# The last weighted sums of a graph kernel, made and scattered in groups of four columns

## What was changed

VectorE goes through a chunk in seven groups of four columns (G4 = 4, GROUPS = 7). For each group it weighs, sums row by row with four dependent multiply-adds, finishes the result and signals. GpSimd waits before each four scatters. The wait for the scatters and the store of the buffers moves from SyncE to VectorE, ahead of the write of R and O. SyncE loads the chunk after next as soon as VectorE is through with a chunk. The first two chunks are written out ahead of the loop.

```diff
-        plan("sum2", ld=2 * TURNS * 16, st=TURNS * 16, scan=CHUNKS, ready=CHUNKS, carry=1, patch=32, patched=16)
+        plan("sum2", ld=2 * TURNS * 16, st=TURNS * 16, ready=ALL, carry=1, patch=32, patched=16)
 # SyncE (layer_streams, as printed above, goes)
-            def scattered(i, b):
-                sp.wait_ge(s_ready, before["sum2", "ready"] + 1 + i)
-                sp.wait_ge(s_sc[b], 16 * C * ((i - b) // 2 + 1) if isinstance(i, int) else (i - b) * (8 * C) + 16 * C)
-
-            layer_streams(
-                "sum2", lambda c, b: [(G[:, b, :], chunk(xl2, c, CD)), (XB[:, b, :], chunk(resid[2], c, CD))],
-                lambda c, b: [(chunk(total_g2, c, CD), R[:, b, 0:CD])], scattered)
+            def load_weighted(i, b):
+                for to, of in ((G, xl2), (XB, resid[2])):
+                    sp.dma_start(to[:, b, :], chunk(of, i, CD)).then_inc(s_ld[b], 16)
+
+            def totals(i, it, b, more=True):
+                sp.wait_ge(s_ready, before["sum2", "ready"] + GROUPS * (i + 1))
+                sp.dma_start(chunk(total_g2, i, CD), R[:, b, 0:CD]).then_inc(s_st[b], 16)
+                if more:
+                    load_weighted(i + 2, b)
+
+            for b in range(2):
+                load_weighted(b, b)
+            paired(sp, TURNS - 1, totals)
+            for b in range(2):
+                totals(CHUNKS - 2 + b, TURNS - 1, b, more=False)
+            for b in range(2):
+                sp.wait_ge(s_st[b], before["sum2", "st"] + 16 * TURNS)
+                sp.wait_ge(s_sc[b], 16 * C * TURNS)
             barrier()
 # GpSimd
-                pool.wait_ge(s_ready, before["sum2", "ready"] + 1 + i)
                 for j in range(C):
+                    if j % G4 == 0:
+                        pool.wait_ge(s_ready, before["sum2", "ready"] + GROUPS * i + j // G4 + 1)
                     scatter(O[:, b, j * D:(j + 1) * D], out, dstq[:, i * C + j:i * C + j + 1], N - 1, s_sc[b])
 # VectorE
-            def weighted2(i, it, b):
+            def weighted2(i, it, b, first=False):
                 step.reset()
                 dve.wait_ge(s_ld[b], before["sum2", "ld"] + 32 * (it + 1))
-                at = bass.ds(i * C, C)
-                step(by_parts(cut(G[:, b, :]), cut(G[:, b, :]), over(Eb[:, 0, at], D), ALU.mult))
-                scans(cut(R[:, b, 0:CD]), cut(G[:, b, :]), same[:, at], R[:, 1 - b, CD - D:CD], D).then_inc(s_scan, 1)
-                dve.wait_ge(s_scan, before["sum2", "scan"] + 1 + i)
-                result(R[:, b, 0:CD], O[:, b, 0:CD], XB[:, b, :], C, over(Ec[:, 0, at], D)).then_inc(s_ready, 1)
-
-            paired(dve, TURNS, weighted2)
+                if not first:
+                    dve.wait_ge(s_st[b], before["sum2", "st"] + 16 * it)
+                    dve.wait_ge(s_sc[b], it * (16 * C))
+                step(dve.memset(col(SCR), 0.0))
+                for g in range(GROUPS):
+                    rows_, at = slice(g * G4 * D, (g + 1) * G4 * D), bass.ds(i * C + g * G4, G4)
+                    some = cut(G[:, b, rows_])
+                    step(tt(some, some, over(Eb[:, 0, at], D), ALU.mult))
+                    for j in range(g * G4, (g + 1) * G4):
+                        row_before = R[:, b, (j - 1) * D:j * D] if j else R[:, 1 - b, CD - D:CD]
+                        step(dve.scalar_tensor_tensor(out=R[:, b, j * D:(j + 1) * D], in0=row_before, scalar=same[:, bass.ds(i * C + j, 1)],
+                                                      in1=G[:, b, j * D:(j + 1) * D], op0=ALU.mult, op1=ALU.add))
+                    result(R[:, b, rows_], O[:, b, rows_], XB[:, b, rows_], G4, over(Ec[:, 0, at], D)).then_inc(s_ready, 1)
+
+            for b in range(2):
+                weighted2(b, 0, b, first=True)
+            paired(dve, TURNS, weighted2, start=1)
```

More of the change, by code:

```diff
@@ L503, in _ @@
             barrier()
[L505 to L526, removed]
             def products_out(phase):
```

## The program it belongs to

```python
alpha = p / (z[dst] + 1e-16)
out = jax.ops.segment_sum(xl[src] * alpha[:, :, None], dst, num_segments=n)
out = out.mean(axis=1)          # one head
return out + bias               # and then: x = x + _L3_gnn_ref(h, ...)
```

## The kernel as it stood

| what | before |
|---|---|
| median of 3 runs (lowest to highest) | 6139.09 us (6133.28 to 6147.22) |
| profiled execution, its time / its span | 6139.83 us / 6138.1 us |
| VectorE busy | 4151.6 us (68%) |
| GpSimd busy | 4084.2 us (67%) |
| TensorE busy | 3822.7 us (62%) |
| mean duration of the 392 scatters | 1012 ns |

### Profiler output for the unedited kernel

How to read it: one execution, slowest core, us unless ns; L and a number is a source line. 1 busy time by engine, 2 the same in 40 slices (tenths; PEclk the granted TensorE clock), 3 DMA queues, 4 the chain that set the end, 5 groups by cost and what they waited for, 6 DMA issues and landing times. The chain is left out here.

```text
span 6138.1 us, 78858 instructions
## 1 busy us (share of the span) xinstructions
PE 3822.7 (62%) x19710; PEld 2610.6 (43%) x19710; DVE 4151.6 (68%) x14950; ACT 2328.9 (38%) x6170; POOL 4084.2 (67%) x4026
## 2 busy tenths in 40 slices
PE   2777788888468868886775555477746557670000
PEld 1444455555245545554554444365635433330000
DVE  6999799999654434443444666566579777776554
ACT  0000477777511111112444555322225489890000
POOL 5777777777767767776775777577700177733776
PEclk9999899999755555555555555577769788995555
DMA  1111344333233323333454354233236567752221
GB/s 40 48 48 48 102 156 150 137 110 104 91 82 102 97 81 102 104 91 99 150 158 137 115 157 145 97 102 102 85 121 228 190 125 146 143 132 78 97 99 66
DMA packets 413631, 685.20 MB, mean 112 GB/s; under 512 B 283685, under 2 KB 290444, under 8 KB 407978
## 3 DMA queue, kind: packets, MB, share of 16 engines
q1 hardware_dynamic: 282410, 542.14, 25.0%
q0 software_dynamic: 130944, 140.05, 12.8%
HBM read 310.94 MB, written 373.78 MB: 112 GB/s over the span
## 5 line engine op out<-in xcount | busy, mean ns | idle before, releaser
L714 POOL DMA_INDIRECT G<-states,srcq x1568 | 1579.0, 1007 | 489.9 <-issue 476.5
L1810 PE MATMUL PS<-ident,HH 128*128 128x128 f32 x2357 | 547.2, 380 | 759.4 <-DVE HH L1308 336.0
L1365 DVE SCALAR_TENSOR_TENSOR R<-R,same,G 128x64 f32<-128x64 f32 x1568 | 448.0, 286 | 763.3 <-DMA G<-states,srcq 584.0
L2085 ACT COPY AT<-PS 128x512 f32<-128x512 f32 (+1 forms) x494 | 284.6, 581 | 1350.8 <-PE PS L1825 864.4
L1810 PEld LDWEIGHTS PS<-ident,HH 128*128 128x128 f32 x2357 | 387.4, 199 | 874.6 <-DVE HH L1308 372.9
L1825 PEld LDWEIGHTS PS<-WD,AT 128*128 128x128 f32 x2358 | 510.5, 319 | 183.6 <-issue 183.2
L827 POOL DMA_INDIRECT out_nodes<-O,dstq x392 | 396.9, 1012 | 276.8 <-DVE O L1145 153.5
L1825 PE MATMUL PS<-WD,AT 128*128 128x64 f32 x2358 | 565.6, 419 | 0.0
L714 POOL DMA_INDIRECT EE<-node_info,srcq x392 | 412.1, 1051 | 133.8 <-issue 133.8
L714 POOL DMA_INDIRECT PG<-in_x,dsti x392 | 406.6, 1037 | 119.4 <-issue 118.5
L714 POOL DMA_INDIRECT G<-states,srci x392 | 404.0, 1031 | 119.4 <-issue 119.4
(11 more groups left out here) (413 smaller groups left out, 10039.5 us busy)
## 6 DMA issues: line engine op xcount, KB each, us to landing
states<-O SPq DMA_DIRECT2D x70, 896.0 KB, 3.8
HH<-states SPq DMA_DIRECT2D x56, 896.0 KB
total<-R SPq DMA_DIRECT2D x56, 896.0 KB, 3.7
XB<-resid SPq DMA_DIRECT2D x42, 896.0 KB, 5.9
states<-HH SPq DMA_DIRECT2D x28, 896.0 KB, 5.0
G<-states,srcq POOLq DMA_INDIRECT x1568, 2.5
resid<-XB SPq DMA_DIRECT2D x28, 896.0 KB, 6.8
xl_of_src<-O SPq DMA_DIRECT2D x14, 1792.0 KB, 6.9
```

The source lines that it names most:

```text
L714: return pool.indirect_dma_start(to, None, table_, bass.IndirectOffsetOnAxis(ap=idx, axis=0), bounds_check=bound, oob_is_err=False).then_i ...
L1365: row = dve.scalar_tensor_tensor(out=R[:, b, j * D:(j + 1) * D], in0=row_before, scalar=same[:, bass.ds(i * C + j, 1)], in1=G[:, b, j * D: ...
L1810: last = pe.transpose(PS[:, 4 + k, q * P:(q + 1) * P], HH[:, b, (g * G4 + q) * D2:(g * G4 + q + 1) * D2], ident[:])
L2085: act.copy(AT[:, k, 0:n * P], PS[:, 4 + k, 0:n * P]).then_inc(s_copied, 1)
```

## Expected

The prediction took GpSimd's scatters to set the pace of the last stage, so only its two ends counted: 6139 - 17.8 (front) - 3.2 (end), about 6118 us, with a range of 6108 to 6128 us.

## Measured

New time over old: 0.9959, so close to no change.

| | before | after |
|---|---|---|
| median (lowest to highest), 6 runs each | 6142.72 us (6133.28 to 6152.47) | 6120.45 us (6110.76 to 6123.35) |
| profiled execution, its time / its span | 6139.83 / 6138.1 us | 6121.02 / 6119.3 us |
| ratio after to before, 95% interval | | 0.9959 [0.9949, 0.9969] |

The medians lie 22.3 us apart. The ratio with its interval stands for 25 us less, between 19 and 31 us (0.41% of 6142.72). The two profiled executions differ by only 18.8 us, because the one of after reached this stage 5.5 us later: its first load was issued at 5575.33 instead of 5569.79. Such drift arises in the earlier stages, which the change leaves alone. So the stage is best read by its own clock, from its first load to the first matmul of the next stage.

What follows compares the result with a forecast made beforehand.

Steps and rivals of the forecast that it cites:

- GpSimd sets the pace: Last stage: 391 scatter periods take 519.2 us, and GpSimd's wait on the next chunk is never what holds it.
- cheaper sums are worth nothing in the middle: Last stage, between its ends: row sums cheaper than the scans gain nothing, as VectorE needs 21 to 25 of 37 us.
- The head start: Front of the last stage: GpSimd waits for one group instead of the whole first chunk, saving about 17.8 us.
- The end: After the last scatter: totals are stored earlier, so the barrier opens right after the landing, about 3 us less.
- GpSimd should not run dry: Later groups of the last stage: each costs VectorE about 3.7 us, against 5.3 us of scatters.
- The scatters' period: Middle of the last stage: 1.328 us per scatter, expected to stay; 1% of it is already 5 us.
- no new contention: Scatters beside row sums: no added slowing expected, since a gather beside row sums took 1.00 us.
- The sum: Whole kernel: 6139 - 17.8 - 3.2, about 6118 us.
- The strongest way to the other side: Row sums slow each of 392 scatters by 0.1 us through shared memory, ending about 6157 us; chance of slower 0.03.

Runs made afterwards that it cites:

- the residual add awaited: Kernel after, but VectorE waits for its own residual add and clears one column after each of a chunk's first six groups: 6117.73 us, ratio 0.9963.

## Review

### Why the prediction was right, and what it did not see

The main cause: GpSimd's 392 scatters, each of which writes one column of results to the output, fill the last stage with no gap but the 0.30 us between any two and three pauses of 1.7 us, and after the change the first of them starts 4.07 us after VectorE does, instead of 22.36. That is 18.3 of the 24.3 us by which the stage got shorter (554.29 to 529.99 us). Shown by taking it away: with everything else of the change kept and GpSimd made to wait for whole chunks of 28 columns, the first scatter came after 22.04 us and the kernel's time was not to be told from the one before (ratio 0.9994 [0.9984, 1.0004]), while the stage kept 6.1 of the 24.3 us. With groups of four columns in the first chunk alone, and whole chunks in the other thirteen, the stage kept 21.5 of the 24.3 us.

Point by point:

- That GpSimd sets the pace and that cheaper sums are worth nothing in the middle: right. In this stage VectorE lost 29 us of busy time with the change (300.4 to 271.3), and as much (to 271.5) in the kernel where GpSimd waited for whole chunks, whose time was not to be told from the one before. VectorE's wait turned from 204.3 us for loads into 130.0 us for scatters that still had to empty its buffers, and nobody waits for it. The early loads alone were not it either: with SyncE's part of the change (early loads and stores) and the old sums and hand-over by chunks, the kernel was 9 us under the one before, between 3 and 15, and the stage 7.5 us shorter, 3.5 of them at its end.
- The head start, put at 17.8 us: measured 18.3. The time to the first scatter had been put at 4.6 us, and here the prediction's sum is wrong: its terms (0.35 for the multiply, 1.6 for four row sums, three passes of 0.4, 0.9 to wake GpSimd) add up to 4.05, not 4.6. That the measured 4.07 is so near the 4.05 is luck, as two errors cancel. Four row sums took 1.25 us and not 1.6: the rows of an earlier layer, from which the 1.6 came, were inside a loop. In the loop of this stage it is 1.57 us too; only the first two chunks, written out, have 1.25. Against that, a wide pass alone takes 0.42 us, not the 0.35 of one in a row of seven, and with the gaps between steps and the clearing of one column ahead of them the wide passes and the clearing took 1.9 us, not 1.55.
- Where the head start comes from: it needs both parts. With sums by scans over the whole chunk and only the finish by groups, the first scatter came after 16.19 us: 6.2 us are owed to the finish by groups, the other 12.1 to weighing and summing by groups, which was done here by row sums. Scans over four columns at a time were not tried.
- The end, put at about 3 us and in the sum at 3.2: measured 3.5 (5.80 to 2.28). With SyncE's part of the change alone the end was 2.28 us too, so it belongs to the store of the sums, which no longer comes last.
- GpSimd should not run dry: right. A group, forecast at 3.7 us, costs VectorE 3.0 us in the first two chunks and 3.54 later; four scatters take 5.1 at the least.
- The scatters' period, expected to stay: from first to last 519.2 us became 516.9. Of this 1.3 us is the first scatter alone, 2.35 us before and 1.01 after. This is the step that the prediction missed, at little cost: it took 1.328 us as a period that stays, but an undisturbed scatter needs 1.285 (0.98 of work and 0.30 of idle), or 502.4 us for 391. Of the 16.8 us above that before, 4.2 are three pauses of GpSimd, and the other 12.6 are added to scatters that run beside VectorE's wide instructions. To expect no new contention was right for the total, but there was old contention to lose. With scans and a finish by groups, the stretch fell to 509.4 us, and that kernel kept 19.6 us of the 24.3 although its first scatter came 12 us later.

The sum was 21.0 us less from a median of 6139.09, which gave 6118. Measured were 6120.45 us from 6142.72: 22.3 us less by the medians, 25 by the ratio. By the stage's own clock it is 24.3: 18.3 at the front, 3.5 at the end, 2.3 in the scatters and 0.2 in the wait for the first load. So the forecast gain was somewhat small, and that the forecast time came within 2.5 us owes something to a starting median that was 3.6 us lower. The strongest way to the other side, row sums that slow each scatter by 0.1 us, did not come true: scatters took 0.98 to 1.00 us beside row sums alone, and the mean of all went from 1012 to 1007 ns.

What lengthens a scatter is settled only in part. In the kernels before and after, 87 of the 392 took more than 1.00 us, all of them beside wide tensor_tensor instructions (256 columns) of VectorE; beside scans of 28 columns or row sums of 64 columns alone they took 0.98 to 1.00. Yet a wide instruction does not always lengthen a scatter: in the kernel before 28, and in the one after 115, ran beside one and took no more than 1.00 us. One wait more between two such instructions brought 3.8 us of scatter time, and nothing that the kernel's time shows. The Trainium skill, "SBUF — State Buffer", section "SBUF: two separate sides", says that VectorE and GpSimd share one pair of ports, which the first to start holds for its whole instruction while the other waits, and that a VectorE instruction with two inputs in SBUF takes part if the GpSimd one reads SBUF. The trace agrees only in part: beside wide instructions 87 scatters took 1.01 to 1.24 us (and the very first before 2.35), but the others beside them, and those beside scans and row sums alone, which have two such inputs as well, took no more than 1.00 us. That the ports are the cause, and what the length of the instruction does to it, was not isolated here.

### What to carry to other kernels

Where one engine works through a stage without a gap, a change to the engine that feeds it is worth what it takes off the time before the first and after the last of that work, and beyond that only what its instructions add to or take off the pacing engine's own while they run side by side (2.3 us here, up to 9.8 in the kernel with scans and a finish by groups). So read the idle time before the first instruction and the rows behind the last one. Hand over a small first piece, here four columns instead of 28, and check that the rest keeps ahead; the pieces need to be small in the first chunk only, or in the second too where its lead is thin. A stage of a few hundred microseconds is compared by its own clock, as runs of the whole kernel differ by 10 us and more from what happens earlier.

### What the runs showed of the hardware

- A scatter of one column per partition costs GpSimd 1.285 us when undisturbed, 0.98 of them busy. Beside wide tensor_tensor instructions of VectorE, some took up to 1.24 us of busy time. With scans and a finish in groups of three such instructions, VectorE ran in step with the scatters, one group every 1.28 us, and only 22 of the 392 took more than 1.00 us.
- GpSimd pauses for 1.7 us behind the 113th, the 225th and the 337th scatter of this stage, in the kernels before and after alike, about 149 us apart. In the kernel with the residual add awaited, the first two pauses began 3.1 and 5.2 us after the last load of a chunk, 1.8 MB in two loads, had been issued, and lasted 6.5 and 5.0 us. What GpSimd does in them, and whether the load is the cause, was not tried.
- Four dependent row sums of 64 columns take 1.25 us in code written out and 1.57 us in a loop with the flag's address from a register; one instruction is 0.28 us in both. In the loop the trace of the kernel after has a register operation of VectorE's sequencer, 0.06 us long, ahead of each of them (336 for the twelve chunks in the loop), and none in the two chunks written out.
